# Second attention as a pipeline over tiles, with the values as weights in column strips

### What is the reference?

```python
q_a, q_t, k_a, k_t, v_a, v_t = ...            # linears of x and the context, heads of 16
q_a, q_t, k_a, k_t = rope(...)
s_a = jnp.einsum('bhtd,bhkd->bhtk', q_a, k_a)
s_t = jnp.einsum('bhtd,bhkd->bhtk', q_t, k_t) * ratio_g
scores = jnp.concatenate([s_a, s_t], axis=-1) / np.sqrt(HD)
w = jax.nn.softmax(scores, axis=-1)
v = jnp.concatenate([v_a, v_t], axis=2)
out = jnp.einsum('bhtk,bhkd->bhtd', w, v)
out = lin(out, W_o, b_o)
x = out + x
xn = (x - mu) / jnp.sqrt(var + EPS) * gamma[e] + beta[e]
x = jax.nn.relu(lin(xn, W_ffn, b_ffn))
```

### What does the change do?

The values become the weights: each head's 16 columns, with 16 columns of ones beside them, are a strip of 32 columns, and the probabilities are the moving operand of 128 columns. Four heads write four strips of 32 partitions of one bank, so the mixed rows come out transposed. ScalarE saves them (`save_o`), and two transposes bring them back to rows for the division. The mix runs one tile behind the scores; probabilities have two rooms; the output linear is two tiles behind, the layer's feed-forward three. The loops are written out.

```diff
-        v1 = big2[:, 0:B * 2 * W1].rearrange("p (b c n) -> p b c n", b=B, c=2)
+        v1 = big2[:, 0:4096].rearrange("p (b c h n) -> p b c h n", b=B, c=2, h=H)
+        o_padT = sb("o_padT", [P, 2, P])
+        pe_room1 = sb("pe_room1", [P, 2 * H * P])
+        probs1 = [[room[:, c * H * P:(c + 1) * H * P].rearrange("p (h n) -> p h n", h=H) for c in range(2)]
+                  for room in (pe_room, pe_room1)]
...
             def exponentials1(t, half):
                 act.wait_ge(C.shifted, count(t, 3, 4))
-                act.wait_ge(C.mixed, count(t - 1, 2 * half + 1, 4))
-                nc.scalar.activation(probs[half][:, :, :], S[half][:, :], ACT.Exp).then_inc(C.expd, 1)
+                act.wait_ge(C.mixed, count(t - 2, 3, 4))
+                nc.scalar.activation(probs1[t % 2][half], S[half][:, :], ACT.Exp).then_inc(C.expd, 1)
...
+            def save_o(t):
+                act.wait_ge(C.mixed, count(t, 3, 4))
+                act.wait_ge(o_rows_ps, count(t - 1))
+                nc.scalar.activation(o_padT[:, :, :], O[0][:, 0:2 * P], ACT.Copy).then_inc(o_saved, 1)
+
+            def attend1(t):
+                for half in range(2):
+                    exponentials1(t, half)
+                if t >= 2:
+                    outT1(t - 2, O[1])
+                if t >= 3:
+                    transposed_z(t - 3, (t - 3) % 2, O[1])
+                if t >= 1:
+                    save_o(t - 1)
...
+            def divide1(t, rows):
+                parts = rows.rearrange("p (e r n) -> p e r n", e=2, r=4)
+                dve.wait_ge(o_rows_ps, count(t))
+                nc.vector.reciprocal(rden[:, :].rearrange("p (e r) -> p e r", e=2), parts[:, :, :, DH1])\
+                    .then_inc(C.rdend, 1)
+                dve.wait_ge(C.rdend, count(t))
+                dve.wait_ge(C.oT_ps, count(t - 1))
+                nc.vector.tensor_tensor(
+                    o_rows[:, 0:P].rearrange("p (r e d) -> p e r d", e=2, d=DH1), parts[:, :, :, 0:DH1],
+                    rden[:, :].rearrange("p (e r) -> p e r", e=2).unsqueeze(3).broadcast_to([P, 2, 4, DH1]),
+                    ALU.mult).then_inc(C.divided, 1)
...
+            def attend1_vecs(t):
+
+                more = t < B - 1
+                if t >= 3:
+                    save_z(t - 3, O[1])
+                if t >= 4:
+                    x4_biased(t - 4, O[1])
+                if t >= 3:
+                    dve.wait_ge(C.y_ready, count(t - 3))
+                    z_sums(t - 3, (t - 3) % 2)
+                if t >= 4:
+                    x4_added(t - 4)
+                if t >= 3:
+                    z_finished(t - 3)
+                if more:
+                    maximum1(t + 1, (t + 1) % 2, 0)
+                if t >= 3:
+                    z_normalized(t - 3, (t - 3) % 2)
+                if t >= 2:
+                    divide1(t - 2, O[1][:, 0:2 * P])
+                if more:
+                    maximum1(t + 1, (t + 1) % 2, 1)
+                if t >= 4:
+                    x4_means(t - 4)
+                if more:
+                    max_operand1(t + 1, (t + 1) % 2)
+                if t >= 4:
+                    x4_variance(t - 4, t % 2)
...
-                elif t % 4 == 0:
-                    pe.wait_ge(rope_hi, 4)
-                    pe.wait_ge(q_narrow, 2 + t // 2)
+                else:
+                    pe.wait_ge(C.mblk_ready, count(t - 1))
+                    if t % 4 == 0:
+                        pe.wait_ge(rope_hi, 4)
+                        pe.wait_ge(q_narrow, 2 + t // 2)
...
-            def mix1(t, r):
...
+            def mix1(t, e, m):
+
+                if not e and not m:
+                    if t == 0:
+                        pe.wait_ge(rope_sum, 8)
+                    pe.wait_ge(C.expd, count(t, 1, 2))
+                    pe.wait_ge(o_saved, count(t - 1))
+                for r, rows in enumerate(QUARTERS):
+                    last = mm(O[0][rows, e * P:(e + 1) * P], v1[:, t, m, 2 * r + e, :],
+                              probs1[t % 2][r // 2][:, (r % 2) * 4 + 2 * m + e, :], start=(m == 0), stop=(m == 1))
+                    if e and m:
+                        last.then_inc(C.mixed, 1)
+
+            def o_transposes(t, rows):
+                pe.wait_ge(o_saved, count(t))
+                if t < B - 1:
                     pe.wait_ge(C.y_ready, count(t - 1))
+                    pe.wait_ge(x4_moments, count(t - 2, 0, 5))
                 for e in range(2):
+                    last = nc.tensor.transpose(rows[:, e * P:(e + 1) * P], o_padT[:, e, :], ident)
+                last.then_inc(o_rows_ps, 1)
...
+            def attend1_mms(t):
+                more = t < B - 1
                 if more:
                     scores_for_max1(t + 1, 0)
-                mix1(t, 0)
...
+                if t < B:
+                    shifted_scores1(t, t % 2)
                 if t >= 2:
-                    last_linear(t - 2, par, bank)
...
+                    o_transposes(t - 2, O[1][:, 0:2 * P])
                 if more:
                     scores_for_max1(t + 1, 1)
-                mix1(t, 1)
-                mix1(t, 2)
+                if t >= 1:
+                    mix1(t - 1, 0, 0)
+                    mix1(t - 1, 0, 1)
+                rows_out(t, O[1])
+                if t >= 1:
+                    mix1(t - 1, 1, 0)
                 if more:
-                    max_transpose1(t + 1, 1 - par)
-                mix1(t, 3)
+                    max_transpose1(t + 1, (t + 1) % 2)
+                if t >= 1:
+                    mix1(t - 1, 1, 1)
+                rows_through(t, O[1])
...
-            for t in range(B):
-                attend1_mms(t, t % 2, O[1] if t < B - 1 else R[1], t < B - 1)
+            for t in range(B + 1):
+                attend1_mms(t)
```

More of the change, by code:

```diff
@@ L36 @@
 V0 = DH0 + 1
-V1 = DH1 + 1
 W0 = H * V0 + VN - V0
-W1 = H * V1 + VN - V1
 (R_BIAS, R_GAMMA, R_BETA, R_LNXW, R_LNXB, R_LNLW, R_LNLB, R_QS, R_KS, R_BQA, R_BQT, R_BKA, R_BKT,
@@ L167, in build @@
         ctxT = big1[:, 5120:6144]
-        rope_t = [[big2[:, 3440 + 512 * i:3952 + 512 * i] for i in range(4)],
+        rope_t = [[big2[:, 4096 + 512 * i:4608 + 512 * i] for i in range(4)],
                   [big1[:, at:at + 512] for at in (7168, 7680, 5120, 5632)]]
@@ L176, in build @@
         k_bf = wkv_s[:, :].bitcast(BF16).rearrange("p (k n) -> p k n", k=2)
-        x3b = big2[:, 5488:6512].rearrange("p (b d) -> p b d", b=B)
+        x3b = big2[:, 6512:7536].rearrange("p (b d) -> p b d", b=B)
         z_rows = y_rows
@@ L220, in build, with __init__ @@
         class Att:
-            def __init__(self, n, mixes):
+            def __init__(self, n, mixes, halves):
                 self.input_ready = loop_sem(f"{n}_input_ready")
@@ L233, in __init__ @@
                 self.mixed = loop_sem(f"{n}_mixed", mixes)
-                self.rdend = loop_sem(f"{n}_rdend", 2)
-                self.divided = loop_sem(f"{n}_divided", 2)
+                self.rdend = loop_sem(f"{n}_rdend", halves)
+                self.divided = loop_sem(f"{n}_divided", halves)
                 self.oT_ps = loop_sem(f"{n}_oT_ps")
@@ L239, in __init__ @@
                 self.y_ready = loop_sem(f"{n}_y_ready")
-        A = Att("a0", 2)
-        C = Att("a1", 4)
+        A = Att("a0", 2, 2)
+        C = Att("a1", 4, 1)
         y_moments = loop_sem("y_moments", 3)
@@ L282, in build @@
         q_narrow = sem("q_narrow")
+        o_saved = loop_sem("o_saved")
+        o_rows_ps = loop_sem("o_rows_ps")
         v1_ones = sem("v1_ones")
@@ L410, in _ @@
             pool.wait_ge(A.mixed, count(B - 1, 1, 2))
-            nc.gpsimd.memset(v1[:, :, :, H * V1:W1], 0.0)
-            nc.gpsimd.memset(v1[:, :, :, 0:H * V1].rearrange("p b c (h n) -> p (b c) h n", n=V1)[:, :, :, DH1:V1],
-                             1.0).then_inc(v1_ones, 1)
+            nc.gpsimd.memset(v1.rearrange("p b c h n -> p (b c h) n")[:, :, DH1:2 * DH1], 1.0).then_inc(v1_ones, 1)
             pow_x(B - 2)
@@ L677, in outT1 @@
                 nc.scalar.activation(oT[:, 0, :], bank[:, 0:P], ACT.Copy).then_inc(C.oT_ready, 1)
[L679 to L685, removed]
+            def save_o(t):
[11 more added lines that the diff above has]
+                    save_o(t - 1)
             upper(6)
-            attend1(0, 0, 0, O[1])
+            attend1(0)
             upper(7)
[L690 to L695, removed]
+            for t in range(1, B):
+                attend1(t)
             def rows_quantized(g):
@@ L703, in silus @@
                 nc.scalar.activation(sil[t % 2], banks[2 + 2 * (t % 2)][:, 0:FF], ACT.Silu).then_inc(silu, 1)
+            outT1(B - 2, O[1])
+            transposed_z(B - 3, 1, O[1])
+            save_o(B - 1)
+            outT1(B - 1, R[1])
+            transposed_z(B - 2, 0, R[1])
             rows_quantized(0)
-            transposed_z(B - 2, 0, R[1])
-            outT1(B - 1, R[1])
             silus(0)
@@ L710, in _ @@
             act.wait_ge(zT_ps, 1)
```

(130 more changed lines are left out.)

### What does the profiler show before the change?

How to read it: one execution, slowest core, us unless ns; L and a number is a source line. 1 busy time by engine, 2 the same in 40 slices (tenths; PEclk the granted TensorE clock), 3 DMA queues, 4 the chain that set the end, 5 groups by cost and what they waited for, 6 DMA issues and landing times.

```text
span 341.4 us, 5734 instructions
## 1 busy us (share of the span) xinstructions
PE 280.9 (82%) x1898; PEld 199.1 (58%) x1898; DVE 247.4 (72%) x629; ACT 124.8 (37%) x223; POOL 107.9 (32%) x85
## 2 busy tenths in 40 slices
PE   0489799857999999999699998849889898655865
PEld 0334344525788788888575455329677777324544
DVE  0689999254567778669867887873567798599893
ACT  0248677203413553343223234642333222411221
POOL 4307999943203414101332222251011111122110
PEclk9999999757999999999789999985999999888885
DMA  8900000000000000100000000000000000000001
GB/s 204 305 4 1 0 0 2 0 0 2 0 2 1 2 2 16 49 2 1 3 0 0 2 1 1 0 0 2 2 0 3 2 2 0 0 1 0 17 15 31
DMA packets 9682, 5.76 MB, mean 17 GB/s; under 512 B 2198, under 2 KB 9146, under 8 KB 9658
## 3 DMA queue, kind: packets, MB, share of 16 engines
q1 hardware_dynamic: 8576, 4.30, 4.8%
q10 hardware_dynamic: 1081, 1.14, 1.0%
HBM read 4.92 MB, written 0.52 MB: 16 GB/s over the span
## 4 chain that ended last, share of the span: by engine, by line
PE 63%; DVE 23%; issue 6%; ACT 4%; DMA 1%; POOL 1%; DVEq 1%; ACTq 1%
PE outs L1419 8%; PE outs L1648 6%; PE ring L1369 4%; PE scores L1404 3%; PE scores L1333 2%; PE scores L1341 2%; PE scores L1344 2%; PE outs L1346 2%; PE outs L1433 2%; PE scores L1335 2%; PE scores L1706 2%; PE ring L1382 2%; DVE wkv_s L844 2%; PE scores L1531 2%; DVE big L913 2%
## 5 line engine op out<-in xcount | busy, mean ns | idle before, releaser
L1648 PE MATMUL outs<-big,pe_room 128*128 128x96 f32 x256 | 35.7, 295 | 2.9 <-ACT pe_room L666 2.1
L360 POOL TENSOR_TENSOR rn<-ssq,mhalf 128x24 f32 (+1 forms) x8 | 33.2, 4170 | 11.2 <-DVE ssq L817 11.2
L1648 PEld LDWEIGHTS outs<-big,pe_room 128*128 128x128 f32 x256 | 33.1, 206 | 5.0 <-ACT pe_room L666 2.7
L1419 PE MATMUL outs<-big,pe_room 128*128 128x96 f32 x256 | 32.9, 280 | 0.6 <-ACT pe_room L555 0.6
L1419 PEld LDWEIGHTS outs<-big,pe_room 128*128 128x128 f32 x256 | 30.4, 192 | 3.9 <-ACT pe_room L555 2.0
L666 ACT ACTIVATE pe_room<-scores 128x1024 f32<-128x1024 f32 x16 | 16.3, 1027 | 41.0 <-PE scores L1630 41.0
L364 POOL TENSOR_TENSOR qkn<-big,rn 128x1536 f32<-128x1536 f32 x8 | 22.2, 2782 | 16.5 <-PE ring L1369 16.4
L854 DVE TENSOR_REDUCE negmax<-ring 128x4 bf16<-128x1024 f32 x16 | 19.6, 1222 | 10.0 <-PE ring L1386 10.0
L1102 DVE TENSOR_REDUCE negmax<-ring 128x4 bf16<-128x1024 f32 x16 | 19.6, 1224 | 9.5 <-PE ring L1607 9.2
L844 DVE CAST wkv_s<-big 128x512 bf16<-128x512 f32 x16 | 11.5, 719 | 16.7 <-ACT big L543 14.8
L441 POOL TENSOR_TENSOR rstd<-vpe,mhalf 128x1 f32<-128x1 f32 x8 | 4.8, 598 | 57.5 <-DVE vpe L1127 57.5
(11 more groups left out here) (256 smaller groups left out, 639.3 us busy)
## 6 DMA issues: line engine op xcount, KB each, us to landing
c_rows<-in_ctx SPq DMA_DIRECT2D x1, 512.0 KB, 4.9
x_rows<-in_x SPq DMA_DIRECT2D x1, 512.0 KB, 6.2
qkn<-in_w SPq DMA_DIRECT2D x1, 512.0 KB, 9.4
wkv_s<-in_wkv SPq DMA_DIRECT2D x1, 512.0 KB, 7.4
out_rows<-x_rows SPq DMA_DIRECT2D x8, 64.0 KB, 1.6
cst<-in_consts ACTq DMA_DIRECT2D x1, 454.0 KB, 6.8
bc<-in_vecs ACTq DMA_DIRECT2D x1, 384.0 KB, 6.7
qkn<-in_qweights SPq DMA_DIRECT2D x1, 384.0 KB, 7.7
```

The lines of the kernel that those rows point to most:

```text
L360: nc.gpsimd.tensor_tensor(rn[:, t, :], ssq[:, t, :], mhalf[:, :], ALU.pow).then_inc(normed, 1)
L1419: last = mm(O[h // 4][:, (h % 4) * VN:(h % 4 + 1) * VN], probs[half][:, e * PAIRS + pair, :], v0[:, t, half, h * V0:h * V0 + VN], start=(h ...
L1648: last = mm(O[r // 2][:, (h % 4) * VN:(h % 4 + 1) * VN], probs[r // 2][:, (r % 2) * 4 + 2 * m + e, :], v1[:, t, m, h * V1:h * V1 + VN], st ...
```

### What were the times without the change?

| | |
|---|---|
| time, median of 3 runs | 344.26 us |
| the profiled execution | 343.22 us, its span 341.4 us |
| PE busy | 280.9 us (82%) |
| DVE busy | 247.4 us (72%) |
| ACT busy | 124.8 us (37%) |
| POOL busy | 107.9 us (32%) |
| chain that ended last, by engine | PE 63%, DVE 23%, issue 6%, ACT 4% |
| mix of the second attention, L1648 PE | x256, 35.7 us busy, 295 ns each |
| exponentials, L666 ACT | x16, 16.3 us busy, first at 229.6, last at 286.0 us |
| maxima, L1102 DVE | x16, 19.6 us busy, 1224 ns each |

### Did it help?

Change in run time: -3.9%.

The kernel takes 329.93 us (median of 4 runs, 328.78 to 330.77) where the kernel before takes 343.69 us (342.92 to 344.43): ratio 0.9609, 95% interval 0.9568 to 0.965, so 13.8 us less. The prediction was 336.5 us with a range from 330 to 342 us: the direction is right, the gain was sized at about half, and the median lies 0.07 us under the range. Executions in which the granted clock was lower and the time over 1.5% above the fastest of the same kernel are left out of all ratios.

The account below looks back on a forecast made before the run. TensorE was taken to bound the old loop, VectorE the new one at 6.2 us a tile. From 344.3 us, 9 us saved and 1 us given back made 336.3; predicted 336.5 us, 330 to 342 us eight times in ten.

Parts of the forecast that it names:

- TensorE bounds the old loop: Second attention's tile loop before the change: TensorE bounds it, with about 6.9 us a tile of 7.74, VectorE 5.9 us.
- the column strips overlap: Mix on TensorE: four column strips stand in the array side by side, so 4.2 us a tile becomes 1.0 us.
- The estimate from row strips: Mix cost taken from the scores' row strips, 64 ns for 256 columns: 1.0 us a tile, 1.6 if loads set the pace.
- The way to the other side: Mix strips do not overlap, instructions stay at 130 ns or more, TensorE keeps 6.9 us: 347 us; slower given 0.07.
- VectorE then sets the pace: Tile loop after the change: VectorE has 5.6 us of work plus 0.6 us of waits, 6.2 us a tile.
- the 0.3 us that were given to the division: VectorE's division in each tile: four small instructions become two, some 0.3 us less.
- six tiles gain 1.5 us each and the first gains little: Tile loop: six tiles at 1.5 us less make 9 us; the first tile gains little.
- hang on the rotations: First tile of the loop: it hangs on the rotations, so it gains little from the change.
- the longer end costs 1 us: After the loop: more rows stand open and the last tile takes one copy and two transposes more, about 1 us back.

### Why was the prediction right in its direction and short in its size?

**The main cause.** The second attention's loop over eight tiles fell from 55.7 to 37.2 us, and it took both halves of the change: the cheap mix and the new order. In a settled tile the mix keeps TensorE busy for 1.5 us in place of 4.1; one more instruction in a row costs 27.5 ns in place of 130. With the new order kept and the probabilities as 128x128 weights again (0.13 us an instruction), the kernel took 355.75 us at best, more than the 344 us of before. The new order lets the saved time count. With the old order kept and half of the mix left out, the tile still took 7.1 to 7.4 us at the full clock and the kernel 340.8 us. Together they gave a tile of 5.46 us and 329.9 us. Each of three pieces of the order is needed for the time: with one room of probabilities it was 360.5 us, with the mix in its own tile's turn 344.3 us, with the next tile's scores behind the shifted ones 348.1 us. The added waits alone do not make up these losses. In the last two, a tile near the full clock took 6.33 and 6.62 us, still well under the 7.69 us of before, and the rest came in tiles where the granted clock was 0.50 to 0.86. That the waits brought the clock down is likely, but no run holds the one and changes the other.

**That TensorE bounds the old loop** was half of the truth. It was busy for about 6.9 of 7.7 us. With half of the mix left out its busy time fell by 1.65 us in the third tile and by 1.06 us in the last, and these tiles became 0.67 us and nothing shorter, at the same full clock. What set the tile was a ring: the scores for the maxima stood behind the transpose of the normalized rows, which stood behind VectorE's last work, and VectorE idled 1.0 us for those scores and 0.45 us for the linears:

```profile
263.30 1.22 DVE L1102 TENSOR_REDUCE negmax<-ring 128x4 bf16<-128x1024 f32 x1 [1.04 <-PE ring L1607]
...
264.97 0.29 DVE L1116 TENSOR_TENSOR y_rows<-outs,big 128x128 f32 x1 [0.45 <-PE outs L1667]
```

A high busy share did not mean a bound.

**That the column strips overlap** was right. The estimate from row strips was 32 ns an instruction, 1.0 us a tile, and TensorE at 4.3 us. One more instruction in a row costs 27.5 ns, which would be 0.9 us, but the mix comes in groups of 8 and 16 and each group of 8 takes 0.42 us, so it is busy for 1.5 us and TensorE for 4.70. The Trainium skill, "TensorE: Matmul & The Clock Gate", section "Part 3: Packing small matmuls — row/col tiling", says the same of both kinds of strips: matmuls in distinct column groups run side by side, 2.38 times as fast with three. By that rule, the trace agrees. The way to the other side, strips that wait for one another at 130 ns, did not come.

**That VectorE then sets the pace, 5.6 us of work and 0.6 us of waits, 6.2 us a tile,** was the mis-sized term. VectorE's work is 4.9 us and its waits 0.55 us, 5.46 us in all. The waits were right. Of the work, the start was too high: 5.9 us a tile came from stretches of 10 us that cut through tiles and ran into the last one, where VectorE already quantizes. Three whole tiles hold 16.70 us, 5.57 each:

```profile
252.36:275.29 22.93, 20.24 (x227) 16.96 (x225) 16.70 (x56) 7.36 (x12) 3.45 (x6) 1.00 0.01 2
```

From there the lengths of VectorE's instructions fell from 6.21 to 5.87 us a tile, 0.34 and close to the 0.3 us that were given to the division. And they overlap more: 0.65 us before, about 0.9 us after, where six operations on the rows stand one behind the other. The sum left that out. Nor is it VectorE alone: 0.80 us more of mix on TensorE, at the same full clock, made the tile 0.67 us longer. It is a ring in which both engines have their part, and the way through the mix was only 0.20 us shorter than the one through VectorE's division. The Trainium skill, "TensorEngine Tiling (Array Packing)", section "PSUM Bottleneck", says that after TensorE has become four times as fast the copying of its results may become the limit. The trace agrees in part: VectorE is busy for 4.90 of 5.46 us, and TensorE still counts.

**That six tiles gain 1.5 us each and the first gains little,** 9 us in all, failed most. Seven intervals gained 18.5 us. The last four gained 1.7 to 2.6 us each, 8.6 in all where 6 were forecast; the first three gained 4.5, 2.2 and 3.4 us, 10.0 in all where about 3 were forecast. The first tile does not hang on the rotations: before, TensorE was busy in it for 9.08 of 10.42 us at a granted clock of 0.52, and its 25 mix instructions in the trace took 235 ns each. After, the mix of the first tile is a turn later and TensorE is busy in that stretch for 3.63 of 5.94 us.

**That the longer end costs 1 us** was wrong by much: it cost 6.7 us. The loop was underrated by 9.5 us and the end by 5.7; that the forecast of 336.5 us came within 7 us is in part luck, as the one error hid the other. The stretch from the last mask to VectorE's start on the first hidden rows of the last feed-forward went from 17.7 to 24.6 us, all that follows stayed at 41 us. Before:

```profile
282.40:300.10 17.70, 12.23 (x84) 9.09 (x82) 12.58 (x49) 5.88 (x10) 3.61 (x6) 0.90 0.00 0
300.10:341.40 41.30, 26.79 (x103) 18.82 (x103) 33.44 (x66) 7.95 (x24) 6.54 (x6) 0.73 0.05 13
```

After:

```profile
263.20:287.80 24.60, 16.11 (x134) 10.47 (x135) 16.98 (x70) 8.02 (x16) 5.12 (x9) 0.72 0.00 1
287.80:328.90 41.10, 24.52 (x102) 17.93 (x101) 33.47 (x65) 7.53 (x23) 6.37 (x5) 0.73 0.05 13
```

VectorE is busy there for 17.0 us in place of 12.6: 4.4 us of work on rows were not saved but moved behind the loop. Another 2.5 us are its idle time (5.1 to 7.6 us), as the last tile's rows go through more steps with less beside them. So 4.4 of the 18.5 us that the loop lost came back. TensorE's granted clock there is 0.72 in place of 0.90, which may have a part in it too. The split is read from the traces; no run tested it.

### What carries over to other kernels?

Before a busy engine is called the bound, follow the ring of one steady turn. Here 1.65 us less of TensorE gave 0.67 us in one tile of the old order and 1.06 us less gave nothing in another, while 0.8 us more of it cost 0.67 us in the new one. When a pipeline is made deeper, count what each engine does in the loop and what is left for after it: work that falls out of the loop comes back at the end, 4.4 us here. And count the filling turns one by one: with little row work and, in part, a low clock the first three tiles gave more than half of the gain.

### What did the runs show of the hardware that was not expected?

- Each run with an added wait also had a lower granted clock, and lost more time than the wait. The kernel after holds the full 2.4 GHz in its settled tiles (granted clock 1.00, idle 0.76 us of 5.46). With the mix in its own turn TensorE waited 0.76 to 1.45 us before the mix in each of the last four tiles, and the granted clock was 0.73 to 0.94 there. With one room of probabilities it stood still for 2.80 us a tile, and the clock was 0.50 to 0.66 in the last three. Changes expected at 335 to 341 us ended at 344 to 360 us. With the mix twice over, which adds work and no wait, the clock was 1.00 in the settled tiles. What brings the clock down is not isolated.
- A busy TensorE was no guard against it: in the one profiled execution with 128x128 weights in the new order (363.89 us, where the best took 355.75) it was busy without a gap from 240.8 to 264.6 us at 0.50, 1.2 GHz. Why the clock did not rise there stays open.
- A matmul with float32 weights of 128x128 took 0.13 us whether 96 or 32 columns moved: the loads, 0.12 us each (27.8 us for 232, 1.96 us for 16), set its time. With weights of 128x32 in column strips, one more that moved 128 columns took 27.5 ns.
